# VectorE's and ScalarE's preparation work stands elsewhere in the first steps of a three-direction recurrent kernel

### Which function is being tuned?

```python
def _gru_step(x, h, wih, whh):
    gi = x @ wih.T
    gh = h @ whh.T
    ir, iz, i_n = jnp.split(gi, 3, axis=-1)
    hr, hz, h_n = jnp.split(gh, 3, axis=-1)
    r = jax.nn.sigmoid(ir + hr)
    z = jax.nn.sigmoid(iz + hz)
    n = jnp.tanh(i_n + r * h_n)
    return (1.0 - z) * n + z * h
...
        def step(h, xr):
            xi = xr.transpose(0, 2, 1).reshape(b * L, c)
            out = _gru_step(xi, h, wih, whh)
            ctx = out.reshape(b, L, c).transpose(0, 2, 1)
            h_new = jnp.tanh(_conv1d(ctx, cw, cb)).transpose(0, 2, 1).reshape(b * L, c)
            return (h_new, ctx)
...
out = jnp.einsum('bchw,oc->bohw', context_map, w_comb) + b_comb[None, :, None, None]
...
x = x + _L0_conv_ref(_gn(x), ...)
```

### What was edited?

In the blocks of the steps 1 to 3, VectorE's pieces of `x` and core normalisations come after the block's last chain operation and no longer between `blend` and `reset_hidden`. From step 4 on they stay where they were. In the opening, the preparation of "conv 2" comes before `gates(2, 0)` and `blend(2, 0)`, that of "rec 2" before the pieces of the second ring, and the first of these pieces comes later than `context_hi(0, 1)` and `tanh_argument(1, 1)`. No operation is added or taken away.

```diff
+CHAIN_FIRST = 4
...
@@ ScalarE, opening()
                 x_hi(FIRST_COLS[1], 2)
+                weights_hi(UNITS.index("conv 2"))
                 gates(2, 0)
                 new_value(2, 0)
                 new_value(0, 1)
-                weights_hi(UNITS.index("conv 2"))
                 context_hi(2, 0)
                 gates(1, 1)
+                context_hi(0, 1)
+                weights_hi(UNITS.index("rec 2"))
                 x_hi(SECOND_RING[0], 2)
-                context_hi(0, 1)
                 x_hi(SECOND_RING[1], 2)
                 hidden(2, 0)
                 hidden_hi(2, 0)
                 x_hi(SECOND_RING[2], 2)
-                weights_hi(UNITS.index("rec 2"))
@@ VectorE, steps(t, j)
                     blend(*now)
-                if isinstance(t, int):
-                    for cells in SPLIT_IN_BLOCK.get((t, j), ()):
-                        x_lo(cells)
-                    for b in CORE_ON_DVE.get((t, j), ()):
-                        normalise(b, core)
-                    if (t, j) == COMB_BLOCK:
-                        weights_lo(UNITS.index("comb"))
+                if isinstance(t, int) and t >= CHAIN_FIRST:
+                    extras(t, j)
                 if exists(nxt[1]):
                     reset_hidden(*nxt)
...
                 if exists(nxt[1]):
                     z_times_h(nxt[0])
+                if isinstance(t, int) and t < CHAIN_FIRST:
+                    extras(t, j)
+
+            def extras(t, j):
+                for cells in SPLIT_IN_BLOCK.get((t, j), ()):
+                    x_lo(cells)
+                for b in CORE_ON_DVE.get((t, j), ()):
+                    normalise(b, core)
+                if (t, j) == COMB_BLOCK:
+                    weights_lo(UNITS.index("comb"))
@@ VectorE, opening()
                 x_lo(FIRST_COLS[1])
+                weights_lo(UNITS.index("conv 2"))
                 blend(2, 0)
-                weights_lo(UNITS.index("conv 2"))
                 context_lo(2, 0)
                 blend(0, 1)
-                x_lo(SECOND_RING[0])
                 reset_hidden(1, 1)
                 context_lo(0, 1)
                 tanh_argument(1, 1)
+                weights_lo(UNITS.index("rec 2"))
+                x_lo(SECOND_RING[0])
                 x_lo(SECOND_RING[1])
                 hidden_lo(2, 0)
                 z_times_h(1)
                 x_lo(SECOND_RING[2])
-                weights_lo(UNITS.index("rec 2"))
```

### What does the profiler show before the change?

How to read it: one execution, slowest core, us unless ns; L and a number is a source line. 1 busy time by engine, 2 the same in 40 slices (tenths; PEclk the granted TensorE clock), 3 DMA queues, 4 the chain that set the end, 5 groups by cost and what they waited for, 6 DMA issues and landing times.

```text
span 345.0 us, 7730 instructions
## 1 busy us (share of the span) xinstructions
PE 321.6 (93%) x2725; PEld 261.2 (76%) x2725; DVE 294.0 (85%) x781; ACT 252.6 (73%) x587; POOL 11.0 (3%) x24
## 2 busy tenths in 40 slices
PE   0589689999999999999999999999999999999995
PEld 0237568888888888888888888888888888874442
DVE  0878999999999999999989989888888888896342
ACT  5879988888888878788777777777777777767600
POOL 2540000000000000000000000000000000000000
PEclk9999999999999999999999999999999999999999
DMA  7900000000000000000000000000000000000555
GB/s 296 409 10 4 0 2 0 2 1 3 2 0 2 3 0 3 2 0 3 0 0 0 0 0 0 0 0 0 0 0 0 0 0 0 0 2 24 171 151 143
DMA packets 11251, 10.61 MB, mean 31 GB/s; under 512 B 2528, under 2 KB 9824, under 8 KB 11232
## 3 DMA queue, kind: packets, MB, share of 16 engines
q1 hardware_dynamic: 11232, 10.36, 8.9%
HBM read 6.16 MB, written 4.19 MB: 30 GB/s over the span
## 4 chain that ended last, share of the span: by engine, by line
PE 83%; DVE 6%; ACT 6%; DMA 2%; issue 1%; POOL 1%; POOLq 0%; SPq 0%; ACTq 0%; DVEq 0%
PE rz_bank L849 22%; PE conv_bank L849 17%; PE rz_bank L852 11%; PE n_bank L849 11%; PE conv_bank L852 8%; PE n_bank L852 5%; DMA x<-x_dram 2%; PE rz_bank L958 2%; PE n_bank L960 2%; PE n_bank L958 2%; PE rz_bank L960 2%; PE n_bank L962 2%; PE rz_bank L962 2%; ACT w_parts L439 1%; ACT ctx_store L445 1%
## 5 line engine op out<-in xcount | busy, mean ns | idle before, releaser
L849 PE MATMUL conv_bank<-ctx_store,w_parts 128*128 (+1 forms) x558 | 106.9, 273 | 4.7 <-DVE ctx_store L711 2.0
L849 PE MATMUL rz_bank<-x_rows,w_parts 128*128 128x256 f16 (+1 forms) x384 | 78.6, 273 | 0.4 <-ACT x_rows L453 0.4
L849 PE MATMUL rz_bank<-h_parts,w_parts 128*128 128x256 f16 x372 | 76.1, 273 | 0.8 <-DVE w_parts L634 0.8
L488 ACT ACTIVATE nval<-npre 128x256 f32<-128x256 f32 x93 | 38.7, 416 | 52.0 <-DVE npre L718 52.0
L476 ACT ACTIVATE rz<-rz_bank,descale 128x512 f32<-128x512 f32 x96 | 65.9, 686 | 9.2 <-PE rz_bank L849 1.4
L849 PEld LDWEIGHTS conv_bank<-ctx_store,w_parts 128*128 128x128 f16 x558 | 54.0, 97 | 18.6 <-DVE ctx_store L711 3.0
L852 PE MATMUL conv_bank<-ctx_store,w_parts 128*128 (+1 forms) x279 | 66.0, 273 | 0.0
L706 DVE SCALAR_TENSOR_TENSOR npre<-n_bank,descale,rz 128x256 f32<-128x256 f32 x93 | 45.0, 484 | 15.6 <-ACT rz L476 14.4
L852 PE MATMUL rz_bank<-x_rows,w_parts 128*128 128x256 f16 (+1 forms) x192 | 52.2, 273 | 0.0
L493 ACT ACTIVATE hval<-conv_bank,biases,descale 128x256 f32<-128x256 f32 x93 | 51.4, 553 | 0.0
L849 PE MATMUL n_bank<-x_rows,w_parts 128*128 128x256 f16 (+1 forms) x192 | 47.1, 273 | 0.0
(11 more groups left out here) (90 smaller groups left out, 408.9 us busy)
## 6 DMA issues: line engine op xcount, KB each, us to landing
x<-x_dram SPq DMA_DIRECT2D x8, 512.0 KB, 8.8
out_dram<-x_rows SPq DMA_DIRECT2D x7, 512.0 KB, 3.3
ctx_store<-weights_dram SPq DMA_DIRECT2D x3, 576.0 KB, 4.9
out_dram<-x_rows SPq DMA_DIRECT2D x2, 256.0 KB, 2.6
ctx_store<-weights_dram SPq DMA_DIRECT2D x1, 192.0 KB, 12.1
biases<-biases_dram SPq DMA_DIRECT2D x1, 2.0 KB, 11.7
```

The source lines that it names most:

```text
L488: nc.scalar.activation(nval[k][:], npre[k][:], ACT.Tanh).then_inc(n_done[k], 1)
L849: last = nc.tensor.matmul(out, w_block(HI, k, n), parts(hi_or_lo), start=start, stop=stop and hi_or_lo == LO, skip_group_check=True)
```

### How fast was the old version?

| what | value |
|---|---|
| time, median of 3 runs | 346.21 us (346.2 to 346.48) |
| the profiled execution's own time | 346.73 us |
| its span | 345.0 us |
| granted TensorE clock over the span | 0.999 |
| busy over the span | PE 93%, VectorE 85%, ScalarE 73% |
| 30 to 40 us, busy us of 10 | PE 8.11, VectorE 8.94, ScalarE 9.10 |
| 40 to 50 us | PE 8.03, VectorE 9.24, ScalarE 9.35 |
| 50 to 60 us | PE 9.16, VectorE 9.90, ScalarE 7.65 |
| 60 to 70 us | PE 10.00, VectorE 9.90, ScalarE 8.16 |

### What was expected?

VectorE was taken as the limit in the gapped stretch, with TensorE gapless from about 53 us; 1.1 + 0.8 + 0.2 = 2.1 us more on VectorE gave about 348.3 us. Predicted: 348.2 us, range 347.0 to 349.4.

### What happened to the run time?

Run time went up by 0.82%.

The changed kernel takes 348.92 us (median of 6 runs, 348.87 to 349.46) against 346.20 us for the kernel before (6 runs, 345.97 to 346.55). The ratio is 1.0082, with a 95% interval of 1.0071 to 1.0092: it is slower by 2.7 us. The profiled execution took 348.89 us and has a span of 347.2 us.

What follows compares the result with a forecast made beforehand.

Steps and rivals of the forecast that it cites:

- three terms on VectorE: VectorE before the gapless stretch: 1.1 us late into the blocks' extras, 0.8 us idle for x_hi and tanh, 0.2 for gates.
- Moved, not removed: Blocks before about 53 us: extras delay the next blend instead of the context tail; gaps change releaser and keep their size.
- The opening: Opening: context for conv(2, 0) about 0.5 us later, new_value(1, 1) some 0.9, VectorE into the blocks' extras about 1.1 late.
- the last term: End of the opening: VectorE enters the blocks' extras about 1.1 us late.
- The wait for the normalisations: At (2, 1): direction 1's tanh stands behind ScalarE's x_hi; VectorE idles about 0.8 us, and some 0.2 for the gates.
- The step that failed: First convolution of the gapless stretch: VectorE's 2.1 us pass to it, giving about 348.3 us, 0.6% slower.
- The rival: Gaps before 53 us: 1.50 us wait and both 0.8 us gaps close, near 344 us; chance of faster 0.07.

### Why was the prediction right, and where it fell short?

The forecast was 348.2 us, slower, from three terms on VectorE that add up to 2.1 us; 348.92 us was measured, 2.7 us slower. The main cause is the order inside the blocks, where VectorE's pieces of `x` and normalisations now stand behind the chain operations: with the blocks' part alone the kernel took 2.12 us more than before (348.25 against 346.13 us), with the opening's part alone 0.79 us more (346.92 us). Times below are from the first convolution on, as that alone can be compared between profiles.

**Moved, not removed.** It was said that VectorE is the limit in the gapped stretch, so that waits for a context tail would turn into waits for the whole context and keep their size. The releaser was right: in place of 0.83 and 0.84 us for VectorE's tail in the middle of two convolutions, TensorE waited 0.56 and 1.05 us for ScalarE's high part of the context at the start of the same two. The size was not: the distances between the starts of the convolutions grew in each of these blocks by about 0.2 us (from 3.44 to 3.68 and from 3.98 to 4.18), which the forecast put at nothing. With the blocks' part alone these two convolutions came 0.22 and 0.41 us late.

**The opening.** It was said that the weights of "conv 2" ahead of the blend delay the context of direction 2 by 0.5 us, that on ScalarE weights and two pieces ahead of the hidden state's tanh delay it further, so that the next tanh comes 0.9 us late, and that VectorE comes 1.1 us late to its pieces and normalisations in the blocks. The mechanism held: the convolution of direction 2's step 0 came 0.51 us late and the next one, which waits for that hidden state, 1.28 us, and VectorE paused 0.49 us for the high part of the context. The size of the last term was too large: VectorE's first blend of the blocks was 0.8 us late, which is also what the opening alone costs to the end.

**The wait for the normalisations.** It was said that the tanh of direction 1 would wait on ScalarE behind a piece of `x` that needs all normalisations, with 0.8 us of idle VectorE and 0.2 us more for the gates. Right: VectorE idled 0.73 us there, and some 0.2 us more before the operation that needs the gates, which began 0.58 us after the one ahead of it, where 0.34 us is seen without a wait. With that piece put last in its ScalarE block the idle time was gone, the distance to the next convolution fell from 5.00 to 4.18 us, and the stretch from the first convolution to the end by 0.81 us (0.5 us by medians, each over the kernel before).

**The step that failed** is the last of the sum: that VectorE's 2.1 us pass to the first convolution of the gapless stretch and that nothing is added behind it. Up to that convolution 2.25 us were measured, and that this is so close is partly luck: 0.3 us too much in the opening stood against 0.4 us in the first two blocks that the sum did not have. Behind it the stretch did not stay gapless: in the next five blocks the pieces of `x` still stood at the end, and the convolutions were 3.06 to 3.10 us apart instead of 2.95. That is 0.65 us, nearly all that the forecast lacked. With the pieces back in the middle for these blocks, the distances were 2.95 us again and the kernel took 0.64 us less from the first convolution to the end (0.5 us by medians, each over the kernel before). In the middle a piece fills two short waits of VectorE, for ScalarE's gates and for the high part of the context, and costs 0.11 us up to the next tanh's argument; at the end it takes its full 0.27 us and the waits stay.

The same filler was missing in the three blocks with normalisations, and here this is read from the timelines and not tested by a run of its own: VectorE's block grew by about 0.2 us each (for one of them 4.17 us from blend to blend where it had been 3.98; for the last, 4.18 us once ScalarE's piece stood last). In the second and third of them the operation ahead of the context's tail and the tail itself start 0.57 us apart, with a wait for ScalarE's high part between them, where it was 0.39 us before; in the first the wait is for the gates.

**The rival** that both 0.8 us waits and the 1.50 us wait would close, with 344 us, did not happen. The 1.50 us wait for weights became one of 2.00 us that ended with ScalarE's high part of the context. The trace of before had little to give there: the weights' tail ended at 36.44 us and the context's high part at 36.38, so that without the wait for the weights the convolution at 36.50 us could have come at most about 0.1 us earlier.

How the opening's 0.79 us divide was not run apart, but ScalarE's timeline gives a reading of it: 0.53 us is the later context of direction 2, as VectorE does the weights of "conv 2" ahead of its blend, and 0.26 us is a piece of `x` that ScalarE did before while it waited for the next context, and now does behind it, ahead of the tanh. By this reading the earlier place of the "rec 2" weights cost nothing, as they stood ahead of that tanh in both kernels.

### What carries over to other kernels?

Chain operations are those that the next step of a direction waits for; the rest is filler. In this kernel filler was cheapest where the chain's next operation would wait anyway: a piece of `x` cost 0.11 us there and 0.27 us at the block's end. "Behind the chain" is not such a place in a loop, as the end of one block is the start of the next. Before such work is moved, look at what the other engine's queue holds: an early operation that needs the moved work holds up everything behind it, here a tanh by 2.3 us. And where the engine had no idle time, moving its work changed which product waited and brought no gain; it made idle time (0.73 us at one place, about 0.2 us per block at others) where there had been none.

### What did the runs show that was not expected?

TensorE's granted clock halved in the opening of some executions. In the kernel with ScalarE's piece of `x` last in block (2, 1), after PE's 2.02 us gap (windows, columns as above):

```profile
30.00:36.00 6.00, 4.67 (x43) 3.89 (x41) 4.96 (x12) 5.22 (x12) 0.00 (x0) 1.00 0.01 4
36.00:37.00 1.00, 0.32 (x3) 0.32 (x4) 0.50 (x3) 0.84 (x2) 0.00 (x0) 0.95 0.00 0
37.00:40.00 3.00, 3.00 (x16) 2.07 (x15) 2.86 (x9) 2.24 (x7) 0.00 (x0) 0.50 0.00 0
40.00:41.00 1.00, 1.00 (x10) 0.80 (x9) 0.99 (x4) 1.00 (x3) 0.00 (x0) 0.84 0.00 0
```

The products start 0.21 us apart at a granted clock of 0.50, that is 1.2 GHz, and 0.11 us apart at 1.00, 2.4 GHz. In the kernel with VectorE's pieces at the block's end only up to block (2, 0), the granted clock fell in the same way, to 0.53 from 37 to 40 us, after a gap of 2.00 us. In the profiles of the changed kernel and of the opening alone, with gaps of 2.00 and 2.01 us at the same place, the clock stayed at 1.00, so the gap's length does not tell them apart, and what does is not shown. It cost nothing here: from convolution (2, 0) to (1, 1) this kernel took 43.51 - 36.69 = 6.82 us and the changed kernel 43.06 - 36.26 = 6.80, since the slower products ran in time that PE would have spent waiting for ScalarE. The Trainium skill, "TensorE: Matmul & The Clock Gate", Part 1, has the two rates, 1.2 and 2.4 GHz, and the trace agrees.
